# Two-layer cross attention on one core: the low parts of the weight slices move from VectorE to GpSimd, in other steps, and the key loads move one step ahead

## The chip, the cores and the metric

The kernel runs on one core of a Trainium2 chip. The metric is the time of one execution on the device in microseconds (us). The kernel before takes 1078.66 us, the median of three runs (1076.71 to 1080.08).

## The reference

Two layers of cross attention, each with its own weights. The queries come from x (2 x 2048 rows of 512), keys and values from a context of 128 rows per batch (1024 wide); 16 heads of 64.

```python
q = (x @ Wq); k = ctx @ Wk; v = ctx @ Wv            # 16 heads of 64
logits = einsum("bhqd,bhkd->bhqk", q, k) * 64 ** -0.5 + col_bias   # -20 * (1 - mask) in four token columns
out = einsum("bhqk,bhkd->bhqd", softmax(logits), v) @ Wo + bo + x
```

The second layer takes the first one's output as x. All is float32. The kernel gets float32 accuracy out of fp32r matrix products by splitting each operand into a high part (a cast to fp32r) and a low part (the operand minus its high part), and summing high x high, low x high and high x low.

## The kernel before

**Work units.** The 4096 rows of x are cut into 8 chunks of 512 query columns per layer, 16 chunks in all (c = 0 to 15; layer 1 begins with c = 8; the batch changes with c = 4, 8 and 12). A chunk has 8 pairs of heads. One step k of the loops is one pair: c = k // 8, s = k % 8, and k runs to 137. Every engine has its own loop over the same steps, and each is written out in order; semaphores alone tie the engines together.

**What a step k does.** TensorE: logits_a(k+1) and logits_b(k) (two matmuls each; lines 576 and 589), probs_v(k-1), 12 matmuls of the output projection (project_out(k-10), line 618), in every fourth step the softmax denominators (line 610), and 12 matmuls of the query projection for step k+3 (line 553). ScalarE: the high parts of the queries (q_hi), the exponentials (exps, line 819), small copies of maxima, the high part of the probabilities (p_hi, line 826), copy_o, o_high, and in steps with s = 1 to 4 the high part of an input tile. VectorE: block_max (line 951), the low parts of the queries, the row sums, join_o (line 1048), add_out (lines 1056, 1061). GpSimd: normalise(k-6) (line 1121), in steps with s = 2 to 5 the low part of an input tile (low_tile, line 1133), probs_low(k) (line 1141, two instructions) and o_low(k-6) (line 1128). SyncE issues nearly all the DMAs, on one queue, in program order: dup_q(k+2) (lines 446 and 448, which copy query rows to other partitions), max_row(k+1) (line 455, one row of maxima), spread (line 473), a weight slice, input tiles, stores, rows_d (line 464, four DMAs in steps with s = 0 and 4), residual tiles, and last the keys.

**Single buffers that bind.** probs, p_hi and p_lo have one buffer: exps(k+1) waits until probs_low(k) is done (plo_done), and the second half of probs_v(k) waits for p_lo(k). logits_a(k+2), in TensorE's step k+1, waits for the DMA of dup_q(k+2); logits_b(k) waits for that of max_row(k).

**Weight slices.** Wo of layer 0, Wq of layer 1 and Wo of layer 1 come in 24 slices of 128 x 512 (n = 0 to 23) through three buffers w_st. SyncE loads slice n two steps before SPLIT_AT[n]; in step SPLIT_AT[n] ScalarE makes the high part (slice_high, line 854) and VectorE the low part (slice_low, line 1072). The load of slice n waits until slice n-3 has its low part. TensorE needs slice i of Wo in step 10 + i (layer 0) and 74 + i (layer 1), slice i of Wq in step 61 + i.

**Keys and values.** When the batch or the layer changes, the first half of ka, kb and vv (pairs 0 to 3) is loaded in the chunk before, the second half in the new chunk, one of the three a step: ka as the DMAs of kh_d and kl_d (line 339), at the layer change with two of ext_d (line 350) ahead of them, then kb, then vv (line 360).

## Time and profile before

| | us |
|---|---|
| median of the three runs | 1078.66 |
| the profiled execution | 1073.48 |
| its span, first to last instruction | 1071.7 |
| TensorE busy | 1041.7 (97%) |
| VectorE busy | 902.2 (84%) |
| ScalarE busy | 863.0 (81%) |
| GpSimd busy | 735.9 (69%) |

The busy times are of the profiled execution. TensorE's granted clock is full in all of the 40 slices of the span. The chain of waits that ended last is 89% TensorE and 4% DMA. A step is best timed by the start of its exponential, since ScalarE has one such instruction a step.

### The profile page before, as it was taken

The page shows a single profiled execution, that of the slowest core. Times are in us where ns is not written, and L with a number is a line of the kernel's source. Part 1 is how long each engine was busy: PE and PEld are TensorE (multiplying, and loading weights), DVE is VectorE, ACT ScalarE, POOL GpSimd, SP SyncE. Part 2 cuts the span into 40 slices and gives each one's busy share as a digit, 9 for nine tenths or more (in the row PEclk, how much of TensorE's full clock was granted, in tenths as well). Part 3 has the DMA queues.
Part 4 walks back from the last instruction along what each step waited for, and adds up shares of the span by engine and source line. Part 5 has one row for each costly group of instructions (what it writes and reads, how often), then busy time and mean ns, then how long its engine had stood idle before and what let it go on. Part 6 is the DMA issues. An engine that isn't in the chain of part 4 may idle for free.

```text
span 1071.7 us, 17561 instructions
## 1 busy us (share of the span) xinstructions
PE 1041.7 (97%) x4832; PEld 861.9 (80%) x4832; DVE 902.2 (84%) x1297; ACT 863.0 (81%) x1674; POOL 735.9 (69%) x579
## 2 busy tenths in 40 slices
PE   6999989999999999999999999999999999999988
PEld 6889977788888888887777777888888788888867
DVE  8777879988888888889998899888888888888874
ACT  5567879888888888888888888888888888888871
POOL 2013459687787778686777758787787778687683
PEclk9999999999999999999999999999999999999999
DMA  7966655363646644364647745363546545353542
GB/s 277 343 205 193 210 151 173 98 180 81 173 121 181 162 124 141 109 172 111 192 132 191 188 138 153 83 185 83 166 126 179 159 121 143 107 166 82 148 125 100
DMA packets 101648, 165.37 MB, mean 154 GB/s; under 512 B 34192, under 2 KB 40496, under 8 KB 100400
## 3 DMA queue, kind: packets, MB, share of 16 engines
q1 hardware_dynamic: 101216, 164.22, 53.3%
q8 instruction: 41, 0.67, 0.3%
q14 instruction: 55, 0.45, 0.1%
q10 hardware_dynamic: 336, 0.02, 0.0%
HBM read 103.83 MB, written 26.28 MB: 121 GB/s over the span
## 4 chain that ended last, share of the span: by engine, by line
PE 89%; DMA 4%; DVE 2%; issue 2%; SPq 1%; ACT 1%; POOL 0%; DVEq 0%; ACTq 0%
PE bank L553 32%; PE bank L618 31%; PE bank L602 9%; PE lg_pair L576 5%; PE lg_pair L589 5%; PE bank L659 2%; PE bank L656 2%; DMA qa<-qa 2%; PE lg_pair L618 2%; DMA o_f<-Wk 1%; PE lg_pair L682 1%; PE bank L682 1%; DVE res L1056 1%; DMA o_f<-Wv 1%; DVE res L1061 1%
## 5 line engine op out<-in xcount | busy, mean ns | idle before, releaser
L1141 POOL TENSOR_TENSOR p_lo<-probs,p_hi 128x512 fp32r<-128x512 f32 x256 | 326.0, 1294 | 213.0 <-ACT p_hi L826 212.3
L735 ACT CAST qa<-bank 64x512 fp32r<-64x512 f32 x256 | 148.9, 582 | 102.7 <-PE bank L553 96.9
L1121 POOL TENSOR_TENSOR o_f<-o_f,bc 128x512 f32<-128x512 f32 x128 | 166.9, 1304 | 87.4 <-DMA bc<-rows_d 87.2
L951 DVE TRANSPOSE_TENSOR_REDUCE mred<-lg_pair 128x32 f32<-128x1024 f32 x128 | 159.6, 1247 | 70.8 <-PE lg_pair L576 70.7
L618 PE MATMUL bank<-o_hi,wo_hi 128*128 128x512 f32 x488 | 195.0, 400 | 7.2 <-DVE res L1061 3.1
L618 PE MATMUL bank<-o_lo,wo_hi 128*128 128x512 f32 x488 | 190.4, 390 | 0.0
L618 PE MATMUL bank<-o_hi,wo_lo 128*128 128x512 f32 x488 | 190.2, 390 | 0.0
L1048 DVE TENSOR_TENSOR o_f<-bank,o_f 64x512 f32<-64x512 f32 x256 | 173.8, 679 | 16.8 <-ACT o_f L833 1.3
L944 DVE TENSOR_TENSOR qb<-bank,qa 64x512 fp32r<-64x512 f32 x256 | 171.3, 669 | 8.3 <-ACT qa L735 4.3
L1128 POOL TENSOR_TENSOR o_lo<-o_f,o_hi 128x512 fp32r<-128x512 f32 x124 | 163.8, 1321 | 6.5 <-DMA v_d<-o_lo 3.4
L833 ACT COPY o_f<-bank 64x512 f32<-64x512 f32 x256 | 149.2, 583 | 9.5 <-POOL o_lo L1128 3.3
L1034 DVE TRANSPOSE_TENSOR_REDUCE dsum<-probs 128x32 f32<-128x1024 f32 x128 | 152.4, 1191 | 0.6 <-ACT probs L819 0.6
L826 ACT CAST p_hi<-probs 128x512 fp32r<-128x512 f32 x256 | 146.2, 618 | 3.2
L742 ACT COPY ident<-mred 32x32 f32<-32x32 f32 x512 | 124.5, 243 | 29.2 <-DVE mred L951 19.7
L553 PE MATMUL bank<-x_hi,wq_hi 128*128 128x512 f32 x512 | 137.8, 391 | 2.0 <-DVE qb L944 2.0
L819 ACT ACTIVATE probs<-lg_pair 128x1024 f32<-128x1024 f32 x128 | 131.4, 1027 | 8.2 <-PE lg_pair L589 4.2
L553 PE MATMUL bank<-x_hi,wq_lo 128*128 128x512 f32 x512 | 136.9, 389 | 0.0
L553 PE MATMUL bank<-x_lo,wq_hi 128*128 128x512 f32 x512 | 136.8, 389 | 0.0
L618 PEld LDWEIGHTS bank<-o_hi,wo_hi 128*128 128x128 f32 x488 | 91.6, 188 | 33.1 <-DVE wo_lo L1072 5.1
L553 PEld LDWEIGHTS bank<-x_hi,wq_hi 128*128 128x128 f32 x512 | 95.5, 188 | 22.2 <-issue 2.5
L553 PEld LDWEIGHTS bank<-x_hi,wq_lo 128*128 128x128 f32 x512 | 96.1, 188 | 20.4
L553 PEld LDWEIGHTS bank<-x_lo,wq_hi 128*128 128x128 f32 x512 | 96.1, 188 | 20.0
(150 smaller groups left out, 1634.4 us busy)
## 6 DMA issues: line engine op xcount, KB each, us to landing
bc<-rows_d SPq DMA_DIRECT2D x128, 256.0 KB
qa<-qa SPq DMA_DIRECT2D x128, 128.0 KB, 2.8
qb<-qa SPq DMA_DIRECT2D x128, 128.0 KB, 2.7
x_f<-x_d SPq DMA_DIRECT2D x36, 256.0 KB, 4.3
x_f<-xT SPq DMA_DIRECT2D x32, 256.0 KB, 4.3
res<-xT SPq DMA_DIRECT2D x32, 256.0 KB, 4.6
x_d<-res SPq DMA_DIRECT2D x32, 256.0 KB, 4.5
res<-x_d SPq DMA_DIRECT2D x28, 256.0 KB, 4.5
```

What stands on the lines that cost most here:

```text
L553: mm = pe.matmul(q_bank(k)[:, :], wt[:, i, t, :], xx[:, c % 2, t, :], start=(n == 0), stop=(n == 3 * XT - 1))
L618: mm = pe.matmul(out_bank(u)[:, :], wt[:, hf, t, kk, :], oo[:, 4 * hf + kk, :], start=(kk == 0 and n == 0), stop=(kk == 3 and n == 2))
L735: nc.scalar.copy(qa[0:D, buf, h, :], q_bank(k)[h * D:(h + 1) * D, :]).then_inc(qhi_done, 1)
L826: nc.scalar.copy(p_hi[:, h, :], probs[:, h, :]).then_inc(phi_done, 1)
L833: nc.scalar.copy(o_f[h * D:(h + 1) * D, k % OBUF, :], pv_ps[h][D:P, :]).then_inc(olo_done, 1)
L944: nc.vector.tensor_tensor(qb[0:D, buf, h, :], q_bank(k)[h * D:(h + 1) * D, :], qa[0:D, buf, h, :], ALU.subtract).then_inc(qlo_done, 1)
L951: nc.vector.tensor_reduce(mred[:, buf, :], lg_pair[buf][:, :].rearrange("p (b q) -> p b q", q=32), AX_X, ALU.max, apply_transpose=True).th ...
L1034: nc.vector.tensor_reduce(dsum[:, k // 4 % 2, 32 * (k % 4):32 * (k % 4) + 32], probs[:, :, :].rearrange("p h (b q) -> p (h b) q", q=32), A ...
L1048: nc.vector.tensor_tensor(rows, pv_ps[h][0:D, :], rows, ALU.add).then_inc(oun_done, 1)
L1121: nc.gpsimd.tensor_tensor(o_f[:, k % OBUF, :], o_f[:, k % OBUF, :], bc[:, k % BBUF, :], ALU.mult).then_inc(on_done, 1)
L1128: nc.gpsimd.tensor_tensor(o_lo[:, i, :], o_f[:, k % OBUF, :], o_hi[:, i, :], ALU.subtract).then_inc(o_done, 1)
L1141: nc.gpsimd.tensor_tensor(p_lo[:, h, :], probs[:, h, :], p_hi[:, h, :], ALU.subtract).then_inc(plo_done, 1)
```

## The change

Three edits. (1) slice_low leaves VectorE's loop and goes into GpSimd's, one step later: in step k GpSimd does the slice of step k-1, after normalise and ahead of low_tile and probs_low. (2) The steps of the 24 slices change. ScalarE's steps were 9 to 16, 54 to 61 and 67 to 74; they are 8 to 15, then 54, 55, 56, 61, 62, 63, 64, 65, then 69, 70, 71, 72, 74, 77, 78, 79. The loads are two steps before these as they were. (3) The keys and values are loaded one step earlier: the first half with s = 4, 5, 6 instead of 5, 6, 7, the second half with s = 0, 1, 2 instead of 1, 2, 3.

```diff
--- before.py
+++ after.py
@@ -231,8 +231,10 @@
 
 
 
+
         L1 = NCH * PAIRS
-        SPLIT_AT = [n + 9 for n in range(8)] + [L1 - 10 + n for n in range(8)] + [L1 + 3 + n for n in range(8)]
+        SPLIT_AT = [n + 8 for n in range(8)] + [L1 + n for n in (-10, -9, -8, -3, -2, -1, 0, 1)] + \
+                   [L1 + n for n in (5, 6, 7, 8, 10, 13, 14, 15)]
         SLICE_OF = {at: n for n, at in enumerate(SPLIT_AT)}
 
         def slice_parts(n):
@@ -515,7 +517,7 @@
                 if PAIRS <= k < LAST and s < XT:
                     load_res(c - 1, s)
 
-                for half, new, at in ((0, c + 1, s - 5), (1, c, s - 1)):
+                for half, new, at in ((0, c + 1, s - 4), (1, c, s)):
                     if k >= 0 and 0 < new < TOTAL and new % CPB == 0 and 0 <= at < 3:
                         if at == 0 and new == NCH:
                             load_ext(new, half)
@@ -1066,11 +1068,6 @@
                 dve.wait_ge(oh_done, k + 1)
                 nc.vector.tensor_tensor(o_lo[:, i, :], o_f[:, k % OBUF, :], o_hi[:, i, :], ALU.subtract).then_inc(o_done, 1)
 
-            def slice_low(n):
-                dve.wait_ge(sl_hi, n + 1)
-                hi, lo = slice_parts(n)
-                nc.vector.tensor_tensor(lo, w_st[:, n % WBUF, :, :], hi, ALU.subtract).then_inc(sl_lo, 1)
-
             for k in STEPS:
                 if ok(k + 1):
                     block_max(k + 1)
@@ -1090,8 +1087,6 @@
                     group_low(k + 1)
                 if k < GROUPS:
                     group_keep(k)
-                if k in SLICE_OF:
-                    slice_low(SLICE_OF[k])
                 if k - UNIT >= 0:
                     add_out(k - UNIT)
                 if TAIL <= k - NORM < LAST:
@@ -1133,6 +1128,11 @@
                 nc.gpsimd.tensor_tensor(x_lo[:, c % 2, t, :], x_f[:, t, :], x_hi[:, c % 2, t, :], ALU.subtract)\
                   .then_inc(x_lo2_done, 1)
 
+            def slice_low(n):
+                pool.wait_ge(sl_hi, n + 1)
+                hi, lo = slice_parts(n)
+                nc.gpsimd.tensor_tensor(lo, w_st[:, n % WBUF, :, :], hi, ALU.subtract).then_inc(sl_lo, 1)
+
             def probs_low(k):
 
                 need(pool, pv_done, k)
@@ -1143,6 +1143,8 @@
             for k in STEPS:
                 if ok(k - NORM):
                     normalise(k - NORM)
+                if k - 1 in SLICE_OF:
+                    slice_low(SLICE_OF[k - 1])
                 if 2 <= k % PAIRS <= XT + 1 and k // PAIRS < TOTAL - 1:
                     low_tile(k // PAIRS + 1, k % PAIRS - 2)
                 if ok(k):
```

GpSimd before, from normalise in step 9 to probs_low in step 10 (o_f is normalise, p_lo is probs_low, o_lo is o_low, x_lo is low_tile):

```order
L1121 TENSOR_TENSOR o_f<-o_f,bc 128x512
L1141 TENSOR_TENSOR p_lo<-probs,p_hi 128x512 x2
L1128 TENSOR_TENSOR o_lo<-o_f,o_hi 128x512
L1121 TENSOR_TENSOR o_f<-o_f,bc 128x512
L1133 TENSOR_TENSOR x_lo<-x_f,x_hi 128x512
L1141 TENSOR_TENSOR p_lo<-probs,p_hi 128x512 x2
```

and the same two steps now:

```order
L1116 TENSOR_TENSOR o_f<-o_f,bc 128x512
L1134 TENSOR_TENSOR wo_lo<-w_st,wo_hi 128x512
L1141 TENSOR_TENSOR p_lo<-probs,p_hi 128x512 x2
L1123 TENSOR_TENSOR o_lo<-o_f,o_hi 128x512
L1116 TENSOR_TENSOR o_f<-o_f,bc 128x512
L1134 TENSOR_TENSOR wo_lo<-w_st,wo_hi 128x512
L1128 TENSOR_TENSOR x_lo<-x_f,x_hi 128x512
L1141 TENSOR_TENSOR p_lo<-probs,p_hi 128x512 x2
```

A subtraction of a slice (wo_lo) stands between normalise and what follows it, and in the second step an input tile stands behind it as well.

VectorE before in step 10, with the slice between join_o and add_out; in the changed kernel the row of line 1072 is gone and the others follow in the same order:

```order
L1048 TENSOR_TENSOR o_f<-bank,o_f 64x512 x2
L1072 TENSOR_TENSOR wo_lo<-w_st,wo_hi 128x512
L1056 SCALAR_TENSOR_TENSOR res<-bank,bo_s,res 128x512
L951 TENSOR_REDUCE mred<-lg_pair 128x32
L944 TENSOR_TENSOR qb<-bank,qa 64x512 x2
```

That is one instruction less a step, in 24 steps.

SyncE's queue before, from the stores and loads at the end of step 64 (the first of layer 1) to the keys of step 65 (rows_d, res, then dup_q as two rows, max_row as qb<-tok):

```order
L464 DMA rows_d<-rec 8x16x32 x4
L371 DMA res<-xT 128x512
L446 DMA qa<-qa 32x1024
L448 DMA qb<-qa 32x1024
L455 DMA qb<-tok 1x32x32
L473 DMA bc<-rows_d 128x1x512
L385 DMA w_st<-Wo 128x512
L319 DMA x_f<-x_d 128x512
L378 DMA x_d<-res 128x512
L371 DMA res<-xT 128x512
L350 DMA ka<-ext_d 32x4x128 x2
L339 DMA ka<-kh_d 64x2x512
```

and now:

```order
L466 DMA rows_d<-rec 8x16x32 x4
L373 DMA res<-xT 128x512
L352 DMA ka<-ext_d 32x4x128 x2
L341 DMA ka<-kh_d 64x2x512
L341 DMA ka<-kl_d 32x2x512
L448 DMA qa<-qa 32x1024
L450 DMA qb<-qa 32x1024
L457 DMA qb<-tok 1x32x32
L475 DMA bc<-rows_d 128x1x512
L321 DMA x_f<-x_d 128x512
L380 DMA x_d<-res 128x512
L373 DMA res<-xT 128x512
```

The rows that write ka now stand ahead of dup_q (qa<-qa, qb<-qa), where they stood a step later behind the input tiles; the slice w_st of step 65 is gone from this place. (All lines of the SyncE part are two further down in the changed kernel.)

## Rows read from the trace of the kernel before

**Rows 1.** Instructions by line: shapes, count | busy us, mean ns | idle before.

```profile
L1072 DVE TENSOR_TENSOR wo_lo<-w_st,wo_hi 128x512 fp32r<-128x512 f32 x16 | 23.4, 1462 | 5.2 <-ACT wo_hi L854 5.1
L1072 DVE TENSOR_TENSOR wq_lo<-w_st,wq_hi 128x512 fp32r<-128x512 f32 x8 | 12.5, 1557 | 2.6 <-ACT wq_hi L854 2.6
```

**Rows 2.** Stretches between exponentials: length, busy us (instructions) by engine, clock, DMA share, GB/s.

```profile
386.96:445.54 58.58, 58.58 (x262) 48.50 (x261) 50.05 (x75) 49.96 (x101) 45.75 (x36) 1.00 0.46 130
163.02:225.69 62.67, 60.37 (x261) 47.72 (x261) 58.98 (x83) 54.60 (x107) 47.37 (x37) 1.00 0.48 140
496.86:560.50 63.64, 60.90 (x262) 47.88 (x261) 60.00 (x83) 54.57 (x108) 45.57 (x36) 1.00 0.53 150
600.20:662.97 62.77, 60.66 (x263) 48.21 (x262) 58.40 (x82) 54.36 (x107) 46.04 (x36) 1.00 0.53 152
342.83:357.68 14.85, 14.76 (x66) 11.94 (x65) 12.46 (x19) 13.02 (x27) 12.61 (x10) 1.00 0.92 235
582.53:600.20 17.67, 15.32 (x65) 11.51 (x64) 13.73 (x20) 13.52 (x28) 13.07 (x10) 1.00 1.00 240
824.19:840.12 15.93, 15.03 (x66) 11.85 (x65) 12.45 (x19) 13.01 (x26) 12.83 (x11) 1.00 0.90 222
```

**Rows 3.** Timeline of an undisturbed step: start, us, instruction, [idle before].

```profile
372.46 1.03 ACT L819 ACTIVATE probs<-lg_pair 128x1024 f32<-128x1024 f32 x1
...
379.20 1.28 POOL L1121 TENSOR_TENSOR o_f<-o_f,bc 128x512 f32<-128x512 f32 x1 [0.20 <-DMA bc<-rows_d]
...
379.71 1.03 ACT L819 ACTIVATE probs<-lg_pair 128x1024 f32<-128x1024 f32 x1
...
382.46 2.54 POOL L1141 TENSOR_TENSOR p_lo<-probs,p_hi 128x512 fp32r<-128x512 f32 x2 [1.97 <-ACT p_hi L826]
```

**Rows 4.** Timeline of step 57, which has a slice.

```profile
519.09 1.56 DVE L1072 TENSOR_TENSOR wq_lo<-w_st,wq_hi 128x512 fp32r<-128x512 f32 x1 [0.38 <-ACT wq_hi L854]
...
520.57 0.68 DVE L1061 TENSOR_TENSOR res<-bank,res 128x512 f32<-128x512 f32 x1
...
521.30 0.50 PE L618 MATMUL bank<-o_hi,wo_hi 128*128 128x512 f32 x1 [0.44 <-DVE res L1061]
```

**Rows 5.** Timeline of GpSimd in step 9.

```profile
157.53 1.29 POOL L1128 TENSOR_TENSOR o_lo<-o_f,o_hi 128x512 fp32r<-128x512 f32 x1 [3.36 <-DMA v_d<-o_lo]
...
160.03 2.51 POOL L1141 TENSOR_TENSOR p_lo<-probs,p_hi 128x512 fp32r<-128x512 f32 x2
162.50 1.74 POOL L1128 TENSOR_TENSOR o_lo<-o_f,o_hi 128x512 fp32r<-128x512 f32 x1
```

**Rows 6.** Timeline of SyncE's DMA issues in step 65.

```profile
575.82 0.72 SPq L446 DMA_DIRECT2D qa<-qa  x1
...
577.80 0.52 SPq L455 DMA_DIRECT2D qb<-tok  x1
...
579.12 0.46 SPq L385 DMA_DIRECT2D w_st<-Wo  x1
...
581.05 1.01 SPq L350 DMA_DIRECT2D ka<-ext_d  x2
...
582.83 0.59 SPq L339 DMA_DIRECT2D ka<-kl_d  x1
```

**Rows 7.** Timeline of TensorE, logits_a(67) and logits_b(66), in step 66.

```profile
581.12 0.61 PE L576 MATMUL lg_pair<-qa,ka 128*128 128x512 f32 x2
581.58 0.62 PE L589 MATMUL lg_pair<-qb,kb 128*128 128x512 f32 x2
```

**Rows 8.** DMA issues from 735 to 800 us: count, KB, median us to landing.

```profile
qa<-qa SPq DMA_DIRECT2D x9, 128.0 KB, 2.3
...
ka<-kl_d SPq DMA_DIRECT2D x1, 128.0 KB, 4.6
```

**Rows 9.** The issue at 583.5 us, dup_q behind the keys.

```profile
qa<-qa SPq DMA_DIRECT2D x1, 128.0 KB, 6.1
```

**Rows 10.** The maxima's issue between 824 and 832 us, also behind keys.

```profile
qb<-tok SPq DMA_DIRECT2D x1, 4.0 KB, 5.0
```

## The prediction

> **What bounds the kernel now.** I read the busy shares first, then the starts of the exponentials, one a step, then the timelines of a plain and of a slow step, then the DMA landings. In a plain chunk TensorE is the bound: eight steps take 58.58 us and TensorE is busy for all of them (first line of [rows 2]). A plain step takes 7.25 us (372.46 to 379.71) [rows 3], so the two of eight with denominators take (58.58 - 6 x 7.25) / 2 = 7.54.
>
> The lengths of other stretches show where that pace is lost. The three stretches of eight steps with slices take 62.67, 63.64 and 62.77 us; VectorE is busy for 58.98, 60.00 and 58.40 of them, against 50.05 in the plain one [rows 2]. So VectorE is the bound there. In a step with a slice, its subtraction runs from 519.09 to 520.65, add_out begins only at 520.57, and TensorE has stood idle for it until 521.30, because the bank of the output projection was not read yet [rows 4]. What is lost: 4.09, 5.06 and 4.19 us, together 13.34.
>
> Two plain steps take 14.50. The pairs at 342.83, 582.53 and 824.19 take 14.85, 17.67 and 15.93: 0.35, 3.17 and 1.43 lost, together 4.95. They are the steps with the second half of the keys, and their DMA share is 0.92, 1.00 and 0.90 against 0.46 [rows 2]. The kernel loses 18.3 us in all at the places that the change touches; more than that it can't give back.
>
> **VectorE without slices.** 24 subtractions of about 1.5 us (23.4 + 12.5 us) go [rows 1]. Without them VectorE does in the slice steps what it does in the plain ones, and there it idles for 8.5 of 58.58 us [rows 2]. TensorE is late next. In layer 1 that gives 5.06 + 4.19 = 9.25 us, if GpSimd hides the work.
>
> **GpSimd in layer 1.** In a plain step normalise runs from 379.20 to 380.48, and then GpSimd idles for 1.97 us until p_hi comes at 382.46 [rows 3]. The slice stands exactly there. Three instructions back to back start 1.25 us apart (157.53 to 160.03 is two of them), and the pair of probs_low takes 162.50 - 160.03 = 2.47 [rows 5]. A step with a slice and no input tile is then 3 x 1.25 + 2.47 = 6.2 of 7.25 us: hidden. With a tile as well it is 7.5. In layer 1 that happens in steps 66 and 75 only, each between lighter ones. The exponential that would suffer is due at T + 7.25, if T is the exponential of the step; probs_low ends at 385.00, T + 5.3 [rows 3], so there is 1.9 us of cover for a delay of 0.6. If the cover were gone it would cost up to 0.6 each. I leave 0.3 us in all: gain 8.95. The high parts move too: ScalarE is busy for 49.96 of 58.58 us in plain steps [rows 2], 8.6 us free, and eight slices cost it about 4.6 (54.60 - 49.96) [rows 2]. Nothing waits for it. The weights come well ahead: Wq's slices at least two steps, Wo's at least one. The load of a slice now waits for GpSimd's slice_low of its own step, ready at T + 2.1 (380.48 + 1.25 = 381.73); SyncE reaches the load at T + 3.8 (579.12, with T = 582.53 - 7.25) [rows 6]: no wait. If it came, dup_q of the next step would be queued behind it.
>
> **GpSimd in layer 0.** Here four steps (10 to 13) have a slice and a tile, and GpSimd begins them with a backlog: o_low of step 8 starts at 157.53 after 3.36 us of waiting for the store of v_d [rows 5], which the change leaves. From there: two instructions to 160.03, the added slice to 161.28, the pair of probs_low(9) to 163.75. exps(10), which started at 163.02 (second line of [rows 2]), now waits until 163.8. Then each step holds four single instructions and the pair, 5.0 + 2.47 = 7.47 us, over the 7.25 of TensorE (in step 12 TensorE's 7.54 rules): exps(14) at 163.8 + 3 x 7.47 + 7.54 = 193.75. From there the slices stand alone and TensorE's pace holds: three plain steps and one with denominators, 29.3 us, so exps(18) at 223.05 instead of 225.69: gain 2.6. From both sides: 4.1 if the backlog costs nothing (the whole loss comes back), and 0.3 with 1.74 us for each slice, the longest instruction of GpSimd in the rows [rows 5]: 0.5 later at the start, 4 x 0.49 more after. I take the value by the spacing 1.25, since that is what GpSimd shows twice in a row.
>
> The 1.74 stands beside a slice of VectorE that reads two operands from SBUF [rows 5]. The Trainium skill (SBUF — State Buffer, Who interferes with whom) says that such an instruction and a reading one of GpSimd lock each other out for a whole instruction, and one with a single SBUF input doesn't. By it no rival is left for the lock once the slices are on GpSimd, and the 2.6 stands; if the ports only shared bandwidth, 0.3 would be nearer. The trace agrees with the lock so far.
>
> **The keys.** The first half (steps with s = 4, 5, 6) lands in steps with few other transfers; with s = 4 it comes right behind the four rows_d issues and can push dup_q back by some tenths, with over 1 us to spare: nothing. If that cover went, about 1 us a boundary.
>
> The second half moves from s = 1, 2, 3 to s = 0, 1, 2. ka then has a whole step more to land, but SyncE now issues it just ahead of dup_q of the next step. At the layer change: the issues of ext_d and of ka take from 581.05 to 583.42, 2.37 us [rows 6]. dup_q(67), issued at 575.82 before, is issued at 578.19. It lands 2.3 us later in a quiet queue [rows 8] and 6.1 behind keys [rows 9]: 580.5 to 584.3. logits_a(67) wants it at 581.12 [rows 7]. The delay is 0 to 3.2 us. max_row(66) follows at about 579.5 (the two dup issues took until about 577.2) and takes 5.0 behind keys [rows 10]: up to 584.5 for a logits_b that ran at 581.58 [rows 7], up to 2.9. Both overlap. The nearest row is the key part itself: 4.6 us to landing when little else runs [rows 8], so from 577.6 to 582.2 at the least, with dup_q behind it. That is 1.1 late or more; between 1.1 and 3.2 I take 2.2. At the other two boundaries the two ext_d are missing, 1.01 us of issue [rows 6]: 1.1 each (0 to 2.1). Sum 4.4.
>
> The Trainium skill (DMA: Bandwidth & Descriptors, Queues, rings and completion order) says that a DMA's semaphore increment lands only after every earlier write of that DMA engine. By it dup_q can't overtake ka, and 1.1 is the least at the layer change; without it the least is 0. The 6.1 against 2.3 agrees.
>
> The two steps that follow remain as loaded as now (tiles, residual, store and keys or values), while the last of the three is relieved. They cost 0.35 and 1.43 now; at the layer change 3.17, with one slice load of 256 KB a step more, which is gone from steps 65 and 66. So at most 0.35 + 1.43 + 1.43 = 3.2; the delay in the first step gives the queue time, and I take half, 1.6. Together 4.4 + 1.6 = 6.0 instead of 4.95: 1.05 us lost. Bounds: 4.95 gained (no delay) and 7.4 + 4.95 - 4.95 = 7.4 lost.
>
> **Sum.** 8.95 + 2.6 - 1.05 = 10.5 us. The profiled execution took 1073.48 (span 1071.7, 1.8 around it): 1063.0. The median of the runs is 1078.66, 5.2 above; the same 10.5 off it gives 1068.2.
>
> **Rivals.**
> A, the keys cure the congestion: with ka a step earlier all DMA waits go, 4.95 gained instead of 1.05 lost, total 16.5: 1062.2. For it: the load is spread away from the step with DMA share 1.00 [rows 2]; against it: the queue before dup_q gets longer. The Trainium skill (SBUF — State Buffer, Summary) gives about 358 GB/s for HBM to SBUF; by that the 1664 KB of a loaded step need 4.6 us, under 7.25, and A would hold. The rows show 222 to 240 GB/s at a share of 0.90 to 1.00, so the trace disagrees.
> B, the keys cost their upper bound, 7.4 lost: 8.95 + 2.6 - 7.4 = 4.15, so 1074.5. For it: dup_q at 6.1 us once already [rows 9]; against it: SyncE's queue is shorter in front of the first key load, with no slice load near it. GpSimd as the bound is the milder case beside it: slices at 1.74 take 2.3 from layer 0, while in layer 1 a step with one is still 3 x 1.25 + 0.49 + 2.47 = 6.7 us of 7.25: 1070.5, inside the forecast's own range.
> C, little changes: ScalarE or the DMAs hold the slice steps at their present length once VectorE is gone; under 3 us gained: about 1077. Against it: add_out ends TensorE's wait there [rows 4].
> D, slower: the DMA queue never drains while the second half comes. dup_q lands as late as my upper bound, 3.2, in all three steps at all three boundaries: 9 x 3.2 = 28.8 instead of 4.95, 23.9 lost against 11.55 gained: 1091. It decides from (11.55 + 4.95) / 9 = 1.8 us a step. Against it: the steps loaded alike lose 0.1 to 1.6 now.
>
> **Chances.** Forecast 0.57, A 0.17, B 0.14, C 0.07, D 0.05. 0.3% is 3.2 us, about what a measurement of this kernel tells from no change. Forecast and A are faster, and so is B by its 4.15, unless it goes a little past it (0.01): 0.87. C and that rest are the same: 0.08. Slower 0.05. The likeliest case's own range is 1065 to 1072 (layer 0 and keys by 2 to 3 us). The range for 8 in 10 reaches down to A and up to B: 1062 to 1074.5.
>
> **What would show it.** After: VectorE's busy time down by about 36 us, GpSimd's up by about 31; steps 55 to 62 and 68 to 75 at 58.6 to 59 us; exps(10) to exps(18) near 60, with ScalarE or TensorE waiting for p_lo; steps 32, 64 and 96 longer by 1 to 2 us with waits for qa<-qa. I am wrong if the slice steps keep 62 us, if the waits for p_lo appear in layer 1, or if steps 64 to 67 together differ from their present sum by over 3 us.

## The result and the profile after

The changed kernel takes 1070.28 us (median of 4 runs, 1069.36 to 1071.30), against 1078.32 for the kernel before in the same session (4 runs, 1076.71 to 1080.08): ratio 0.9941, with a 95% interval of 0.9922 to 0.9961. It is faster by 4 to 8 us: the ratio is 6.4 us, the two medians lie 8.0 apart. The forecast was 1068.2. The two profiled executions are 4.1 us apart: 1069.37 (span 1067.6) against 1073.48 (span 1071.7). That execution of the kernel before is 3.2 us faster than the fastest of its other four, so everything below that is counted between traces makes the changes look smaller than the medians do; why it was faster is open.

That is not the forecast come true term by term. The two terms for the slices were right and the one for the keys was much too small, as the rest shows. To sum the losses I compare each step, from exponential to exponential, with the plain pace (7.25 us, and 7.53 in every fourth step) and call what is above it the step's loss.

The busy times on the page after:

```profile
span 1067.6 us, 17561 instructions
PE 1040.7 (97%) x4832; PEld 866.2 (81%) x4832; DVE 871.6 (82%) x1273; ACT 860.3 (81%) x1674; POOL 763.0 (71%) x603
PEclk9999999999999999999999999999999999999999
```

VectorE does 30.6 us less than before and GpSimd 27.1 us more, against 36 and 31 forecast. The sums by line are the forecast's: 35.9 us of subtractions went [rows 1] and 31.0 came. Busy time counts overlapping records once, and neighbours overlap by 0.04 to 0.1 us, more of them in a busier engine. The list of GpSimd's instructions by line (shapes, count | busy us, mean ns | idle before):

```profile
L1134 POOL TENSOR_TENSOR wo_lo<-w_st,wo_hi 128x512 fp32r<-128x512 f32 x16 | 20.7, 1292 | 0.0
L1123 POOL TENSOR_TENSOR o_lo<-o_f,o_hi 128x512 fp32r<-128x512 f32 x124 | 162.1, 1308 | 6.7 <-DMA v_d<-o_lo 3.5 <-ACT o_hi L846 3.1
L1134 POOL TENSOR_TENSOR wq_lo<-w_st,wq_hi 128x512 fp32r<-128x512 f32 x8 | 10.3, 1291 | 0.0
```

A slice takes 1.29 us here, against 1.46 and 1.56 us on VectorE [rows 1]. o_low's mean fell from 1321 to 1308 ns. The stretches, chosen between exponentials (length, busy us and instructions of PE, PEld, DVE, ACT, POOL, then granted clock, DMA share, GB/s):

```profile
164.91:224.16 59.25, 59.25 (x260) 48.23 (x261) 49.25 (x74) 53.10 (x107) 55.19 (x44) 1.00 0.49 140
497.51:541.57 44.06, 44.06 (x198) 36.49 (x197) 37.66 (x57) 39.05 (x78) 38.42 (x31) 1.00 0.56 159
541.57:557.87 16.30, 14.89 (x66) 11.88 (x65) 12.40 (x19) 13.02 (x27) 12.48 (x11) 1.00 0.71 169
597.06:655.63 58.57, 58.57 (x262) 48.51 (x261) 49.93 (x75) 52.64 (x105) 51.54 (x41) 1.00 0.54 150
334.05:358.33 24.28, 22.80 (x98) 17.72 (x97) 18.62 (x28) 19.51 (x40) 17.95 (x15) 1.00 0.82 224
572.64:597.06 24.42, 22.54 (x98) 17.80 (x97) 18.62 (x28) 20.03 (x41) 20.12 (x16) 1.00 0.82 225
809.59:819.18 9.59, 7.56 (x33) 5.66 (x32) 6.50 (x10) 6.50 (x13) 4.84 (x4) 1.00 0.82 204
819.18:828.29 9.11, 9.11 (x35) 7.34 (x34) 5.89 (x10) 6.50 (x13) 6.82 (x6) 0.81 0.86 218
```

These answer [rows 2]. Steps 68 to 75 (line 4) take 58.57 instead of 62.77 us: the plain pace to a hundredth, with TensorE busy throughout. Steps 55 to 60 (line 2) are at plain pace too, but steps 61 and 62 (line 3) take 16.30 where 14.50 is plain. Steps 10 to 17 (line 1) take 59.25 instead of 62.67. The steps with the second half of the keys are the losers. Steps 33 to 35 and 65 to 67 take 24.28 and 24.42 where three plain steps take 21.75 (lines 5 and 6), step 97 alone 9.59 and step 98 another 9.11 (last two lines). In the last line TensorE is busy for all of the 9.11 us, at a granted clock of 0.81, which no stretch of before showed; the page's row of the clock, one digit for 27 us, reads 9 in all 40 slices and hides it.

By group, after less before, the start of the exponential at the edges:

| steps | change, us | what lies in them |
|---|---|---|
| 8, 9 | +1.04 | GpSimd's backlog before the first slices |
| 10 to 17 | -3.42 | layer 0's slices |
| 32 to 36 | +2.17 | keys, second half, chunk 4 |
| 55 to 62 | -3.28 | slices (-5.08), keys, first half (+1.80) |
| 63 to 65 | +2.18 | keys, second half, chunk 8 |
| 66, 67 | -2.69 | the same, with no slice any more |
| 68 to 75 | -4.20 | slices |
| 96 to 100 | +2.76 | keys, second half, chunk 12 |

In step 8 alone the new steps cost 0.5 us, in every kernel that has them: ScalarE's high part of the first slice now stands ahead of exps(9). It is not lost in the end, since with VectorE at the new steps, or with GpSimd's part cut small, step 9 gives it back (both below).

The groups sum to -5.4; the work before step 8 (+0.85) and after the last (+0.5) brings this to the -4.1 of the spans. Every other step is the same to 0.1 us. Slices: 1.04 - 3.42 - 5.08 - 4.20 = -11.7. Keys: 2.17 + 1.80 + 2.18 - 2.69 + 2.76 = +6.2.

**Where a key step loses.** SyncE's issues in step 97 (start, us, engine, line, instruction), whose exponential starts at 809.59:

```profile
809.61 0.40 SPq L373 DMA_DIRECT2D res<-x_d  x1
810.11 0.90 SPq L341 DMA_DIRECT2D ka<-kh_d  x1
811.06 0.58 SPq L341 DMA_DIRECT2D ka<-kl_d  x1
811.73 0.61 SPq L448 DMA_DIRECT2D qa<-qa  x1
...
817.26 0.56 SPq L448 DMA_DIRECT2D qa<-qa  x1
817.32 0.73 PE L578 MATMUL lg_pair<-qa,ka 128*128 128x512 f32 x2 [1.72 <-DMA qa<-qa]
818.36 0.70 PE L591 MATMUL lg_pair<-qb,kb 128*128 128x512 f32 x2 [0.31 <-issue]
```

The issue at 811.73, by its issue and landing (count, KB, us to landing):

```profile
qa<-qa SPq DMA_DIRECT2D x1, 128.0 KB, 5.5
```

The two ka DMAs stand ahead of dup_q (qa<-qa). It is issued 2.14 us after the exponential, against 0.54 in the kernel before, 1.6 us later; then it needs 5.5 us to land instead of 3.0 in the same step before, or the 2.3 of a quiet queue [rows 8]. It lands at 817.2, and TensorE, which wants it for logits_a(99), has stood for 1.72 us. The other places look alike: dup_q of step 65 is issued at 576.05 and needs 4.4, that of step 61 is issued at 544.32, after ext_d and ka, and needs 4.6.

### The profile page after: what moved, and what is told of

Read it like the earlier page. It is cut to its first block, busy times and chain, and to the rows that moved or that the text cites. A ratio compares the mean times of both kernels' runs of the same rounds, so it can differ in the third digit from the quotient of the medians.

```text
span 1067.6 us, 17561 instructions
## 1 busy us (share of the span) xinstructions
PE 1040.7 (97%) x4832; PEld 866.2 (81%) x4832; DVE 871.6 (82%) x1273; ACT 860.3 (81%) x1674; POOL 763.0 (71%) x603
## 4 chain that ended last, share of the span: by engine, by line
PE 86%; DMA 5%; SPq 3%; DVE 2%; ACT 2%; issue 1%; POOL 0%; ACTq 0%; POOLq 0%
PE bank L555 30%; PE bank L620 29%; PE bank L604 10%; PE lg_pair L578 5%; PE lg_pair L591 5%; DMA qa<-qa 3%; PE bank L661 2%; PE bank L658 2%; PE lg_pair L620 2%; DMA o_f<-Wk 1%; DMA res<-Wv 1%; SPq L341 1%; SPq L466 1%; ACT probs L821 0%; SPq L305 0%
## 5 line engine op out<-in xcount | busy, mean ns | idle before, releaser
L1123 POOL TENSOR_TENSOR o_lo<-o_f,o_hi 128x512 fp32r<-128x512 f32 x124 | 162.1, 1308 | 6.7 <-DMA v_d<-o_lo 3.5
L620 PEld LDWEIGHTS bank<-o_lo,wo_hi 128*128 128x128 f32 x488 | 92.2, 189 | 19.6
```

The source lines that it names most:

```text
L620: mm = pe.matmul(out_bank(u)[:, :], wt[:, hf, t, kk, :], oo[:, 4 * hf + kk, :], start=(kk == 0 and n == 0), stop=(kk == 3 and n == 2))
L1123: nc.gpsimd.tensor_tensor(o_lo[:, i, :], o_f[:, k % OBUF, :], o_hi[:, i, :], ALU.subtract).then_inc(o_done, 1)
```

## The experiments

My theory after the result: the slices give what was forecast. The keys lose because their DMAs now stand in front of dup_q in SyncE's one queue, which delays its issue, and more so its landing, by their bytes. Rivals: the slices' new steps alone would have done it; GpSimd's queue costs the rest; the total load of a step matters and not its order.

### The slices alone

The changed kernel with the old steps for the keys:

```diff
-                for half, new, at in ((0, c + 1, s - 4), (1, c, s)):
+                for half, new, at in ((0, c + 1, s - 5), (1, c, s - 1)):
```

> Edits 1 and 2 alone: low parts of the slices on GpSimd in the new steps, keys where they were. Theory: the slices gave all of what was gained, the key move took about half of it back. Then steps 54 to 76 and 10 to 18 read as in the changed kernel, the first half of the keys costs nothing again (steps 61, 62 at 7.25), the second half 0.3 us at chunk 4, 1.4 at chunk 12 and about 1.5 at chunk 8 (its slice loads are gone from steps 65 and 66): about 13 us under the kernel before, ratio 0.988. Rival: the key steps cost the same wherever they stand, and the difference to the changed kernel is in the startup: ratio 0.994.

Ratio 0.9855 (0.9831 to 0.9879), 1062.69 us. Its stretches (steps 10 to 17, 55 to 62, the three key steps 65 to 67, and 97 to 99):

```profile
164.03:223.26 59.23, 59.23 (x260) 48.19 (x261) 49.13 (x74) 53.10 (x106) 55.16 (x44) 1.00 0.49 140
494.40:552.97 58.57, 58.57 (x262) 48.49 (x261) 50.06 (x75) 52.06 (x104) 50.21 (x41) 1.00 0.57 158
567.75:590.65 22.90, 22.30 (x97) 17.52 (x96) 18.91 (x28) 20.02 (x41) 19.96 (x16) 1.00 0.84 208
803.45:826.10 22.65, 22.30 (x97) 17.58 (x96) 18.83 (x28) 19.50 (x39) 17.51 (x14) 1.00 0.83 212
```

Steps 55 to 62 are at the plain pace now (58.57), so the 1.80 of the changed kernel in 61 and 62 belong to the keys. The span is 13.1 us under before. The slice steps give 11.5, as in the changed kernel. The rest is in the key steps, which lose 2.8 us where they lost 4.95: with VectorE relieved and no slice load in steps 65 and 66, the keys where they were cost less than before. Against this kernel, the move of the keys costs 9.0 us of span.

### The keys alone

The kernel before with only the keys moved (against before):

```diff
-                for half, new, at in ((0, c + 1, s - 5), (1, c, s - 1)):
+                for half, new, at in ((0, c + 1, s - 4), (1, c, s)):
```

> Edit 3 alone: keys one step earlier, slices on VectorE in the old steps. Theory: 4 to 7 us slower than before, steps 33 and 97 longer by 1.3 and 2.3 us as in the changed kernel, step 61 hardly longer, since no slice load is in step 60 here: ratio 1.004 to 1.006. Rival: the loss needs the new slice loads beside it, ratio 1.000.

Ratio 1.0035 (1.0021 to 1.0050), 1081.51 us: slower, by a little less than the 1.004 expected. The losses in the steps of the second half are 2.50, 4.17 and 2.16, together 8.8 instead of 4.95. That is about what the same steps lose in the changed kernel (9.4), but the move costs less here, 3.9 us, because before they lost 4.95 already; with the slices alone they lose 2.8, so there it costs 6.6. Most of the loss is again in the first step at which it begins (1.76 in 33, 3.33 in 65, 1.27 in 97; the last was expected at 2.3). The first half costs nothing here: steps 61 and 62 lose 1.04 where they lost 1.08 in before. VectorE's slices hold those steps in both kernels. Two more things differ from the changed kernel there and were not separated: here no slice load stands in step 60, and the issue of ext_d takes 0.93 us instead of 1.77. The dup_q of step 61 is issued 1.73 us after its exponential instead of 2.75, lands in 4.5 us, and TensorE doesn't wait for it.

### The slices' two halves

GpSimd's slice_low at the old steps (against the changed kernel, the keys at their old steps too):

```diff
-        SPLIT_AT = [n + 8 for n in range(8)] + [L1 + n for n in (-10, -9, -8, -3, -2, -1, 0, 1)] + \
-                   [L1 + n for n in (5, 6, 7, 8, 10, 13, 14, 15)]
+        SPLIT_AT = [n + 9 for n in range(8)] + [L1 - 10 + n for n in range(8)] + [L1 + 3 + n for n in range(8)]
```

> Edit 1 alone: low parts on GpSimd, one step behind ScalarE, with the old steps of the slices, keys where they were. Theory: layer 1 gains nearly as in the changed kernel (8 to 9 us); in layer 0 the slice is ready only at about T + 2 of the step in which TensorE wants it at T + 0.4, so steps 10 to 17 lose 1 to 1.7 us at the start and then keep GpSimd's pace of 7.5: layer 0 gives 1 us or less. About 9 to 10 us under before, ratio 0.991. Rival: GpSimd hides it all and the new steps are worth nothing: ratio 0.988.

Ratio 0.9991 (0.9974 to 1.0009), 1076.76 us: nothing is left of the gain, where 0.991 was expected. Layer 1 gains (steps 55 to 62 lose nothing and 68 to 75 0.24 us), but in layer 0 steps 10 to 13 lose 7.95 us instead of 1.38, and steps 14 to 17 lose 4.1 instead of 2.7. The key steps too lose more, 7.4 instead of 4.95. The timeline of TensorE shows who is late:

```profile
168.64 0.80 PE L619 MATMUL bank<-o_hi,wo_hi 128*128 128x512 f32 x1 [3.19 <-POOL wo_lo L1133]
```

The first slice of Wo is needed in step 10, and GpSimd, a step behind ScalarE, does it only in step 10. The wait of 3.19 us is not all of the 5.88 that step 10 loses: from 168 to 174.8 the granted clock is 0.50, and the matmuls start 0.43 us apart, as in this stretch:

```profile
170.00:172.00 2.00, 2.00 (x6) 1.52 (x5) 0.52 (x1) 1.38 (x3) 2.00 (x2) 0.50 0.70 236
```

The last section comes back to this. So the new steps of layer 0 are no gain in themselves; they are what allows GpSimd to do slices a step behind.

VectorE's slice_low at the new steps (against before, the keys as before):

```diff
-        SPLIT_AT = [n + 9 for n in range(8)] + [L1 - 10 + n for n in range(8)] + [L1 + 3 + n for n in range(8)]
+        SPLIT_AT = [n + 8 for n in range(8)] + [L1 + n for n in (-10, -9, -8, -3, -2, -1, 0, 1)] + \
+                   [L1 + n for n in (5, 6, 7, 8, 10, 13, 14, 15)]
```

> Edit 2 alone: new steps of the slices, low parts still on VectorE, keys where they were. Theory: VectorE stays the bound in each step that has a slice, whatever step that is: about 0.7 us a step for 24 steps as before, less 1.5 us at chunk 8 whose slice loads moved away: ratio 0.998. Rival: the steps with input tiles were what cost, and steps without them are free on VectorE too: ratio 0.993.

Ratio 0.9959 (0.9944 to 0.9975), 1073.67 us: about 4 us of the 15 that both edits give together, between the two cases of the expectation (by the profiled executions 1.6 of 13.1). Steps 10 to 17 still lose 3.7 us, steps 55 to 60 1.4, steps 62 to 67 4.3 (with the keys) and steps 68 to 81 4.3. Neither edit gives the whole by itself: the new steps spread VectorE's load a little, and they let GpSimd take the slices in time.

### What GpSimd still costs in layer 0

Two kernels with the keys at their old steps. In the first, GpSimd does the slice of its own step between probs_low and o_low (against the changed kernel):

```diff
-                if k - 1 in SLICE_OF:
-                    slice_low(SLICE_OF[k - 1])
 ...
                 if ok(k):
                     probs_low(k)
+                if k in SLICE_OF:
+                    slice_low(SLICE_OF[k])
```

> Slices only (keys where they were), and on GpSimd the low part of a slice is made in ScalarE's own step, behind probs_low instead of ahead of it. Theory: in layer 0 GpSimd's row of work stays 7.5 us a step in steps 10 to 13, but p_lo comes 1.25 us earlier in it, so the 1.9 us that it may be late hold for all four steps: exps(10) no longer waits, steps 10 to 13 take 7.25 (7.53 in step 12), 1.5 to 2 us under e1, ratio 0.984. Rival: the pace of 7.5 is what counts and shows all the same: ratio as e1, 0.9855.

In the second the low part of slices 0 to 4 is cut to 8 of each 128 columns:

```diff
+                cut = slice(0, 8 if n < 5 else P)
-                nc.gpsimd.tensor_tensor(lo, w_st[:, n % WBUF, :, :], hi, ALU.subtract).then_inc(sl_lo, 1)
+                nc.gpsimd.tensor_tensor(lo[:, :, cut], w_st[:, n % WBUF, :, cut], hi[:, :, cut], ALU.subtract).then_inc(sl_lo, 1)
```

> Slices only, and the low parts of slices 0 to 4 are cut to 8 of each 128 columns (the rest of them is left out), so that GpSimd's work in steps 9 to 13 is nearly what it was before. Theory: GpSimd's chain made exps(10) late and steps 10 to 13 7.5 long; now they are 7.25 (7.53 in step 12), and exps(10) comes 0.8 us earlier relative to exps(8). Rival: ScalarE, which has slice and input tile in steps 9 to 12 and needs 7.25 us for its row, or the late dup_q of step 9 holds them: steps 9 to 13 as in e1.

The first: ratio 0.9849 (0.9832 to 0.9867), 1060.89 us. The second: 1059.78 us in one run. Steps 10 to 13 of the first, then of the second:

```profile
163.08:192.76 29.68, 29.68 (x132) 23.99 (x130) 25.04 (x38) 27.61 (x55) 29.68 (x25) 1.00 0.59 171
```

```profile
164.68:193.77 29.09, 29.09 (x131) 24.08 (x130) 24.68 (x37) 27.59 (x56) 27.48 (x26) 1.00 0.58 172
```

Steps 9 to 13 lose 1.69 us with the slices alone, 0.41 in the first kernel here and nothing in the second (0.19 less 0.20). So GpSimd's queue in layer 0 costs 1.7 us, a figure near the 1.5 that the prediction left there (4.09 - 2.6), and 1.3 of them come from the order within the step: a slice ahead of probs_low holds up the exponential, one behind it doesn't. That is in the traces; the times don't show it: the ratios, 0.9849 and 0.9855, have intervals that overlap nearly whole.

### The keys: order in the queue, or load

The changed kernel, each key or value load issued one step later in number but right behind dup_q, max_row and spread, not at the step's end:

```diff
+                ck, sk = (k - 1) // PAIRS, (k - 1) % PAIRS
+                for half, new, at in ((0, ck + 1, sk - 4), (1, ck, sk)):
+                    if k >= 1 and 0 < new < TOTAL and new % CPB == 0 and 0 <= at < 3:
 ...                     (load_ext, load_k, load_v as before; the loop at the step's end goes)
```

> The changed kernel with each of its key and value loads issued some 4 us later: not at the end of step s but in step s + 1, behind dup_q, max_row and spread. Bytes and their rate stay. Theory: the first long step (33, 65, 97, and 61) comes from keys standing ahead of dup_q in SyncE's order, both late in issue and in the queue; it goes back to 7.25 to 7.5, while steps 34 and 98 keep some 0.3 to 1 us each, since the load per step is as before: 5 to 7 us under the changed kernel, ratio 0.988. Rival: the queue's fill alone decides, and the long step only moves one on: ratio 0.993 to 0.994.

Ratio 0.9868 (0.9848 to 0.9888), 1062.62 us. Steps 65 to 67, 97 to 99, and 61 and 62:

```profile
569.49:592.33 22.84, 22.16 (x97) 17.73 (x96) 18.63 (x28) 20.05 (x41) 20.10 (x16) 1.00 0.76 214
804.96:827.26 22.30, 22.21 (x98) 17.86 (x97) 18.63 (x28) 19.52 (x40) 17.66 (x15) 1.00 0.77 216
540.20:554.71 14.51, 14.51 (x66) 12.02 (x65) 12.41 (x19) 13.01 (x27) 12.14 (x11) 1.00 0.57 148
```

SyncE in its step 97, where the order is now dup_q, maxima, spread, keys:

```profile
805.49 1.00 SPq L448 DMA_DIRECT2D qa<-qa  x1
...
808.11 0.65 SPq L475 DMA_DIRECT2D bc<-rows_d  x1
808.85 0.63 SPq L341 DMA_DIRECT2D ka<-kh_d  x1
```

The keys come only four instructions later than in the changed kernel, with the same bytes beside the same tiles. The dup_q issued at 805.49 lands in 2.9 us instead of 5.5. The second half loses 2.3 us instead of 9.4, steps 61 and 62 nothing instead of 1.80. Order decides, not the load of the step.

The next kernel spreads the load instead: the slices alone, with the keys in steps that carry little, at the step's end:

```diff
-                for half, new, at in ((0, c + 1, s - 4), (1, c, s)):
+                for half, new, at in ((0, c + 1, {5: (0, 2), 6: (1,)}), (1, c + 1, {7: (0,)}), (1, c, {1: (1,), 3: (2,)})):
+                    for what in at.get(s, ()):
```

> Slices only, with the keys by the load of the steps: first half ka and vv with s = 5, kb with s = 6; second half ka with s = 7 of the chunk before, kb with s = 1, vv with s = 3. Theory: what costs is a key load in a step that already has input tile, residual and store; with two of those three steps relieved, the 3 us that e1 still loses at chunks 4, 8 and 12 fall to 1 us or less: ratio 0.9835. Rival: ka and ext_d with s = 7 just ahead of dup_q cost what they did with s = 0 in the changed kernel, 1 to 2 us at each boundary: ratio 0.987 or more.

Ratio 0.9886 (0.9864 to 0.9909), 1065.40 us. It does no better than the keys at their old steps, and the 0.9835 expected was missed. The place that the rival named, ka and ext_d with s = 7, cost nothing either; the loss came elsewhere. Chunk 8's first step is at plain pace, but step 62 loses 1.54 us, where ext_d, ka and vv together now stand ahead of dup_q, and at chunk 12 step 98 loses 1.19 with kb alone ahead of it. Fewer bytes in a step don't help while they are ahead of dup_q.

### Issue time or bytes

The changed kernel, the second half's ka DMAs cut to 4 rows each, so that the issues stay and the bytes go; the rest of these keys is left out:

```diff
+                    if c and half and dst is ka:
+                        rows = slice(rows.start, rows.start + 4)
```

> The changed kernel, but the two DMAs of ka's second half carry only 4 rows each of 64 and 32 (the other rows are left out), at the same places of SyncE's order. It tells the time of the issue from the time in the queue. If the long steps 33, 65, 97 come from the bytes ahead of dup_q, they fall from 1.3, 2.2, 2.3 us to 0.3 us or less (1 us at step 65, where the ext_d loads stay); if they come from SyncE's issue being late, they stay at two thirds or more. I expect the bytes to be most of it: the dup_q of step 97 is issued 1.6 us later than before but lands 5.5 instead of 3.0 us after its issue.

One run: 1067.36 us. Steps 97 and 33 have fallen from 2.34 and 1.33 us of loss to none, step 65 from 2.19 to 0.02 (1 us was expected there, for ext_d). The dup_q of step 97, issued at 811.87 of this trace, landed so:

```profile
qa<-qa SPq DMA_DIRECT2D x1, 128.0 KB, 2.7
```

It is 2.7 us without the bytes and 5.5 with them. But the short ka DMAs also take less time to issue, 0.29 us each instead of 0.90 and 0.58, so this dup_q is issued 1.26 us after its exponential, not 2.14: the issue time shrank with the bytes. What a late issue does by itself is seen in step 65, where ext_d still stands ahead:

```profile
576.74 0.57 SPq L450 DMA_DIRECT2D qa<-qa  x1
```

That is 2.44 us after the exponential (574.30), later than the 2.14 of step 97 in the changed kernel. It landed in 2.8 us, and the step lost nothing. So a late issue of that size alone is covered; the bytes ahead of dup_q are what TensorE waits for. The loss of the steps behind stays (1.58 in step 66 and 0.91 in step 98). There it is kb, with all its bytes, that stands ahead of dup_q; that this is the cause is argued, not shown.

The Trainium skill (DMA: Bandwidth & Descriptors, Queues, rings and completion order) has the semaphore increment of a DMA land only after every earlier write of that DMA engine. The 5.5 against 2.7 agrees with it, but would also come out if the transfers merely shared the engines' bandwidth; no run here separates the two.

### Versions made of the parts

The slice behind probs_low together with the keys behind spread:

> Slices as in e6 (GpSimd, behind probs_low, new steps) and keys as in e5 (behind spread of the step after). Theory: the two gains add, since they lie in different steps: 1.2 us in steps 9 to 13 from e6 and 0.5 us at the keys from e5: ratio 0.984 (0.982 to 0.986). Rival: the keys' share is noise of the DMA queue and nothing but e6's gain is left: the same within what can be measured as e6, 0.985.

Ratio 0.9864 (0.9846 to 0.9881), 1062.01 us. And the same with the keys in lighter steps, behind spread:

```diff
+                for half, new, at in ((0, c + 1, {5: (0,), 6: (1, 2)}), (1, c + 1, {7: (0,)}), (1, c, {2: (1,), 3: (2,)})):
```

> As e10, with the keys in other steps, also behind spread: first half ka with s = 5, kb and vv with s = 6, second half ka with s = 7 of the chunk before, kb with s = 2, vv with s = 3. Theory: a load in a step costs when step and load together fill the queue and dup_q stands right behind; ka out of s = 1 leaves the queue empty before kb, so that steps 33 to 36, 65 to 68 and 97 to 100 lose under 0.5 us each chunk, 1 us less than e10: ratio 0.983. Rival: kb alone in a step with input tile, residual and store costs the same 1.2 us at chunk 12 as in e8, and the 896 KB with s = 6 cost more: ratio 0.985 or more.

Ratio 0.9851 (0.9828 to 0.9873), 1061.16 us. Neither adds to what the slices alone give, and both expectations were missed. The traces show small shifts of loss (the first loses 1.39 us in step 34, the second 1.19 in step 68, perhaps because its last value load meets a slice load, a tile and a residual), and the five versions at 1060.9 to 1062.7 us can't be told apart. All five beat both kernels; the simplest is the slices alone, with the keys left where they were.

## Why the prediction was right and where it was not

| term | forecast, us | measured, us |
|---|---|---|
| slices, layer 1 | -8.95 | -9.28 |
| slices, layer 0 | -2.6 | -2.38 |
| keys, first step of the second half, three times | 4.4 | 5.86 |
| keys, the steps behind it | 1.6 | 3.54 |
| keys, first half | 0 | 1.80 |
| keys as they were | -4.95 | -4.95 |
| sum | -10.5 | -5.4 |

**VectorE was the bound of the slice steps: right.** Take its subtractions away and TensorE rules, at the plain pace to 0.01 us. No wait for p_lo of any size appeared in layer 1. ScalarE's high parts, moved as well, cost nothing in the end: the 0.5 us of step 8 is regained in step 9 where nothing else is late. With VectorE at the new steps most of the loss stayed, so it was the engine and not the steps.

**GpSimd in layer 0: right, and by the steps that the prediction named.** It put exps(10) 0.8 us later; it came 1.04 later, counted from exps(8), after a wait of 0.87 us for p_lo. It took a spacing of 1.25 us for the added slice, and the timeline of GpSimd in step 9, to be read beside [rows 5], has it:

```profile
158.56 1.31 POOL L1123 TENSOR_TENSOR o_lo<-o_f,o_hi 128x512 fp32r<-128x512 f32 x1 [3.54 <-DMA v_d<-o_lo]
159.81 1.31 POOL L1116 TENSOR_TENSOR o_f<-o_f,bc 128x512 f32<-128x512 f32 x1
161.07 1.28 POOL L1134 TENSOR_TENSOR wo_lo<-w_st,wo_hi 128x512 fp32r<-128x512 f32 x1
162.29 2.54 POOL L1141 TENSOR_TENSOR p_lo<-probs,p_hi 128x512 fp32r<-128x512 f32 x2
```

The lower bound with 1.74 us a slice is out: between 155 and 230 us no single instruction of GpSimd takes over 1.31 us, where two of before took 1.74 (one in [rows 5]). With the slices left on VectorE at the new steps two of 1.76 and 1.74 us are there again, at 162.17 and 168.91. The Trainium skill (SBUF — State Buffer, Who interferes with whom) says that an instruction of VectorE with two inputs in SBUF contends with one of GpSimd that reads SBUF, over a shared port pair that is an exclusive lock; the slice is such an instruction, and in this stretch the 1.74 comes and goes with it, so the traces agree. (Before 140 us both kernels have single ones of up to 2.9 us.)

**The keys: the direction was right, the size was not.** The forecast had a loss of 1.05 us; measured are 6.3. What failed is a cover, the queue, and a term that the forecast didn't have at all, TensorE's clock:

- The first half was costed at nothing, since dup_q would be pushed back "by some tenths, with over 1 us to spare". At the layer change SyncE first issues a slice load, rows_d (2.5 us), ext_d (1.8) and both ka DMAs, and dup_q follows at 544.32, 2.75 us after its exponential. It then lands 4.6 us later, at 548.9, for a matmul that had waited 1.41. The cost was 1.80 us at this boundary and nothing at the two others, which have neither ext_d nor a slice load there (steps 29 and 93 take 7.25 us each; dup_q of step 29 follows 0.92 us after its exponential). I had counted the issue of the added DMAs as some tenths, but not their bytes ahead of dup_q, nor that rows_d and a slice load before them leave SyncE no slack. How much of the 1.80 is the slice load's and how much ext_d's was not separated.
- The first step of the second half was taken as 2.2, 1.1 and 1.1; it measured 2.19, 1.33 and 2.34. At chunk 8 the number was exact, but by a middle value of a wide range (1.1 to 3.2): dup_q was issued 2.9 us later after its exponential than before, not 2.37, landed in 4.4 us, and TensorE waited 1.84. At chunk 12 I subtracted the issue time of the missing ext_d, 1.01 us, from the delay. What delays dup_q is the bytes of ka in the queue: in the kernel with 4 rows in each of these DMAs ext_d still stands there, and step 65 loses nothing.
- The following steps were taken at half of what they cost before, 1.6, "the delay in the first step gives the queue time". They cost 3.54, but 1.86 of it is step 98, and that is no wait: from 818.36 on TensorE is not idle once until step 99 is over, and the step's 9.11 us are all busy at a granted clock of 0.81, about 1.7 us of lost clock (9.11 x 0.19). The dup_q issued at 817.26, behind kb, took 7.7 us to land and cost nothing. The other steps lose 1.68 together, so the 1.6 was near for the queue. What was missing is a price for the slow work behind a long wait (the last section).

The rivals: A is out, as the keys cured nothing. The 222 to 240 GB/s held against it are no ceiling, though: the window from 818 to 820 us in the last section moved 334. B had the keys at 7.4 lost; 6.3 is near it, and by the profiled executions the time is 1069.4 against a forecast of 1063.0 and B's 1069.3 (4.15 off 1073.48). The median sits nearer to the forecast, since in the runs the two kernels are 8.0 us apart (interval 4.2 to 8.4) and in the traces 4.1. So the forecast and the median agree to 2 us in part by chance: a term that was 5.2 us too small is hidden by a profiled pair that lies closer together than the medians do. Read by its size in the traces, the loss on the keys is case B's, though not by B's way: the first steps lost 5.86 and not their bound of 7.4, and the rest came from the first half and the clock. C is out by steps 55 to 75, D by the steps that keep the plain pace.

**What I should have read.** The gain of the keys' step was named as "a whole step more to land". The trace of before has one wait put down to ka, of the weight load for logits_a(68), at the layer change:

```profile
589.77 0.30 PEld L576 LDWEIGHTS lg_pair<-qa,ka 128*128 128x128 f32 x2 [1.66 <-DMA ka<-kl_d]
```

and the landing of this ka, issued at 582.83:

```profile
ka<-kl_d SPq DMA_DIRECT2D x1, 128.0 KB, 6.1
```

It landed at about 588.9, 0.4 us after TensorE had stopped at 588.53; dup_q(68), issued behind it at 583.53 with 6.1 us to landing [rows 9], came at about 589.6. So dup_q was the last even there, whatever the label says. At chunk 12 ka landed at 829.5 and TensorE stood only from 830.2. An earlier ka alone had next to nothing to give, and it stood to lose by being ahead of a transfer that is waited for.

## What to carry to other kernels

Where one queue carries both bulk loads and small transfers that somebody waits for, a bulk load's place is right behind the urgent ones of its step: the same load four instructions earlier cost 7 to 9 us here. A load is worth moving earlier only if the trace shows a wait that it ends, and the landings tell that better than the label of a wait: where two transfers are needed, look which landed last. Cost each edit of a change on its own before summing: here two edits gave 1.45%, the third took back 0.9%, and the time of all three looked like a success.

## What the runs showed of the hardware that I had not expected

After a stall of about 2 us TensorE went on at half clock for some 3 us. In the changed kernel, TensorE in windows of 2 us (length, busy us and matmuls, granted clock, DMA share, GB/s):

```profile
814.00:816.00 2.00, 1.60 (x8) 1.00 0.79 170
816.00:818.00 2.00, 0.68 (x2) 1.00 0.96 191
818.00:820.00 2.00, 1.69 (x7) 0.85 1.08 334
820.00:822.00 2.00, 2.00 (x6) 0.50 0.99 186
822.00:824.00 2.00, 2.00 (x9) 0.80 0.55 117
```

and two matmuls of the same kind on either side of the recovery:

```profile
820.60 0.63 PE L620 MATMUL bank<-o_hi,wo_lo 128*128 128x512 f32 x1
...
823.00 0.39 PE L620 MATMUL bank<-o_hi,wo_lo 128*128 128x512 f32 x1
```

The engine stood from 815.6 to 817.3 and again for 0.3 us before 818.36. From about 819.5 to 822.7 the granted clock is 0.50, which is 1.2 instead of 2.4 GHz. The matmuls start 0.43 us apart instead of 0.23, some eight of them: 8 x 0.2 = 1.6 us, most of what step 98 loses. So a late DMA can be paid for twice, once as the wait and once as the slow work behind it. The other place of this kernel with a lower clock is near its end, where TensorE stood for 1.40 and 0.20 us before 1030.24 and the clock was 0.50 from 1032 to 1034; that stall has nothing to do with the keys, and some nine slow matmuls there are behind the 0.5 us of the tail.

Other traces have it too. The keys alone: a wait of 2.39 us that ended at 587.08, then 0.50 until about 590 (0.93 over steps 65 to 67). GpSimd at the old steps: the 3.19 us that ended at 168.64, where the clock was at 0.50 from 168 to 174.8, and 2.00 us that ended at 596.19. The ka DMAs of 4 rows: 2.56 us that ended at 59.23. Within their spans, the profiled executions of the kernel before, of the slices alone and of the slice behind probs_low with the keys behind spread have none. But of the 23 other executions of the kernel before that were timed beside the first experiments, 19 list a mean granted clock of 0.995 to 0.998, so that kernel isn't free of it either. All four executions of the changed kernel list 0.997 or 0.998, three of the four of the slices alone 1.000.

Not every stall does it: the waits of 1.41 us at 548.98 and of 1.84 us at 580.49 were followed by full clock, and so was one of 2.06 us with VectorE at the new steps. The stall of 1.4 us near the end stands in every kernel at the same place, and in three of the thirteen traces a clock of 0.50 followed it. So the length of one stall doesn't tell by itself whether the clock falls, and the 1.7 us of step 98 may be absent from another execution of the same kernel.

GpSimd does these 128x512 subtractions in 1.29 us each (1.25 apart), while VectorE took 1.46 to 1.56 us for the same ones beside a busy GpSimd [rows 1]. So the move made the work itself shorter too.
